# Two key lists of unequal length: 1536 and 2560 columns in place of 2048 and 2048

**Profile.** One profiled execution on the slowest core, in us unless ns is written; L12 is line 12 of the kernel. 1 busy time (PEld: TensorE's weight loads), 2 busy tenths in 40 slices (PEclk: granted clock), 3 DMA queues, 4 the chain that ended last, 5 costly groups with the idle time before them and its releaser, 6 DMA issues.

```text
span 2797.8 us, 22266 instructions
## 1 busy us (share of the span) xinstructions
PE 1005.1 (36%) x4867; PEld 677.9 (24%) x4867; DVE 2125.7 (76%) x4081; ACT 779.9 (28%) x1624; POOL 1205.9 (43%) x1234
## 2 busy tenths in 40 slices
PE   5777777499932110079633333341000000000000
PEld 3445545266621110046422222220000000000000
DVE  5999899999979994799588899895654313822888
ACT  3555555244421010034332322331100000000443
POOL 0000000000000003777777777777777777736740
PEclk8776677599965555589866666665555555555555
DMA  2222324992200002123212121214212112332676
GB/s 63 72 68 72 76 71 161 393 148 75 78 31 0 0 0 24 27 61 87 70 39 44 39 44 39 44 42 57 36 20 24 20 19 15 47 42 83 190 247 224
DMA packets 259502, 202.29 MB, mean 72 GB/s; under 512 B 101592, under 2 KB 207445, under 8 KB 258902
## 3 DMA queue, kind: packets, MB, share of 16 engines
q1 hardware_dynamic: 189766, 114.21, 17.7%
q0 software_dynamic: 46336, 44.61, 8.6%
q10 hardware_dynamic: 23314, 42.60, 4.7%
HBM read 94.51 MB, written 107.07 MB: 72 GB/s over the span
## 4 chain that ended last, share of the span: by engine, by line
POOL 38%; DVE 16%; issue 15%; PE 13%; DVEq 11%; DMA 3%; ACT 2%; SPq 0%; ACTq 0%; POOLq 0%
POOL sb_rows_g L782 36%; PE bank L1022 4%; DVE sb_xi L1677 4%; PE bank L1012 3%; DVEq L1693 3%; DVE sb_inv L1382 2%; DVEq L1413 2%; PE bank L938 2%; DVEq L1403 2%; DVE sb_xi L1684 1%; DVE sb_y_new L2170 1%; DVE sb_stats L1355 1%; DVE sb_y_new L2177 1%; DVEq L1408 1%; POOL sb_agg L782 1%
## 5 line engine op out<-in xcount | busy, mean ns | idle before, releaser
L782 POOL DMA_INDIRECT sb_rows_g<-scr_node,sb_srcs x1024 | 1001.6, 978 | 312.1 <-issue 312.1
L1684 DVE TENSOR_TENSOR sb_xi<-sb_xi 128x512 f32<-128x512 f32 (+2 forms) x852 | 427.5, 568 | 45.3 <-ACT sb_xi L1171 31.1
L1001 PE MATMUL bank<-sb_ident,sb_xi 128*128 128x128 f32 x448 | 99.3, 410 | 531.2 <-DVE sb_xi L1684 280.2
L782 POOL DMA_INDIRECT sb_hid_y<-scr_level,sb_row_at x8 | 7.9, 984 | 602.1 <-DVE sb_row_at L1441 599.9
L1677 DVE TENSOR_TENSOR sb_xi<-sb_xi 128x1024 f32<-128x1024 f32 (+2 forms) x258 | 243.5, 944 | 26.1 <-ACT sb_xi L1176 9.2
L1022 PE MATMUL bank<-sb_w,sb_hid_y 128*128 128x128 f32 x2048 | 262.6, 282 | 0.0
L1012 PE MATMUL bank<-sb_tnT_in,sb_w 128*128 128x512 f32 x512 | 241.3, 624 | 57.7 <-DVE sb_sinks L1789 33.5
L1678 DVE TENSOR_TENSOR sb_xi<-sb_xi 128x1024 f32<-128x1024 f32 (+2 forms) x258 | 246.0, 954 | 0.0
L1022 PEld LDWEIGHTS bank<-sb_w,sb_hid_y 128*128 128x128 f32 x2048 | 238.3, 192 | 29.0 <-issue 29.0
L1194 ACT ACTIVATE sb_hid_y<-bank,sb_b1c 128x512 f32<-128x512 f32 x256 | 163.6, 691 | 235.7 <-PE bank L1012 233.8
L1001 PEld LDWEIGHTS bank<-sb_ident,sb_xi 128*128 128x128 f32 x448 | 85.5, 216 | 543.3 <-DVE sb_xi L1684 286.6
(11 more groups left out here) (339 smaller groups left out, 2132.6 us busy)
## 6 DMA issues: line engine op xcount, KB each, us to landing
scr_expert_out<-sb_y_new ACTq DMA_DIRECT2D x64, 512.0 KB, 3.8
sb_y_in<-scr_expert_out SPq DMA_DIRECT2D x32, 1024.0 KB, 6.8
scr_state<-sb_zeros POOLq DMA_DIRECT2D x6, 4096.0 KB, 54.7
sb_rows_g<-scr_node,sb_srcs POOLq DMA_INDIRECT x1024
scr_state<-sb_state SPq DMA_DIRECT2D x16, 768.0 KB, 6.1
scr_tnT<-sb_tnT SPq DMA_DIRECT2D x34, 256.0 KB, 2.0
sb_tnT_in<-scr_tnT ACTq DMA_DIRECT2D x34, 256.0 KB, 2.6
sb_xa<-in_x SPq DMA_DIRECT2D x64, 128.0 KB, 2.5
```

The lines of the kernel that those rows point to most:

```text
L782: pool.indirect_dma_start(to, None, table, bass.IndirectOffsetOnAxis(ap=index, axis=0), **kw).then_inc(s, 16)
L1001: last = pe.transpose(bank[b][:, m * P:(m + 1) * P], src[:, (4 * b + m) * P:(4 * b + m + 1) * P], ident[:, :])
L1684: last = dve.tensor_tensor(vb[:, :, d, :, c], va[:, :, d, :, 0], va[:, :, d, :, 1], ALU.min if c == d else ALU.max)
```

**Old kernel.**

- time, median of 3 runs: 2801.37 us (2800.27 to 2801.69)
- profiled execution, span: 2797.8 us
- VectorE (DVE) busy: 2125.7 us, 76%
- GpSimd (POOL) busy: 1205.9 us, 43%
- TensorE (PE) busy: 1005.1 us, 36%
- ScalarE (ACT) busy: 779.9 us, 28%
- row gathers (POOL, L782, `sb_rows_g`): 1024, 978 ns each; 312.1 us idle ahead of them, all "issue"
- first and last half step that reads gathered rows (L1933): 1392.6 and 2467.4 us
- gathers issued at L782 from 1086 to 1393 us, and to 1418 us: 238, and 19 more

**Reference program.**

```python
# x: (4, 64, 64, 128); xi, r, w: 1x1 convolutions of the normalised x
x = x + sum(w * patches3x3(xi), axis=-1)
t = x.reshape(4, 4096, 128); tn = layernorm(t)   # M = 16384 nodes
# _forward(tn, edge_index, ...): edge_index (2, 524288), drawn from 0..32767
h = (x_flat @ W_gat).reshape(M, 4, 4)
a_src = (h * att_src).sum(-1); a_dst = (h * att_dst).sum(-1)
e = leaky_relu(a_src[src] + a_dst[dst], 0.2)       # one per edge and head, and a loop per node
ee = exp(e - segment_max(e, dst)[dst])
alpha = ee / (segment_sum(ee, dst)[dst] + 1e-16)
agg = segment_sum(h[src] * alpha, dst) + b_gat
scores = layernorm(agg).reshape(M, 4, 4).mean(1)
# softmax over the top 2 of 4 experts, each gelu(x @ W1 + b1) @ W2 + b2
out = t + sum(gate[e] * expert[e](tn))
```

**Patch.** Paired runs of 32 are split as before, but the minima are a stage of 2048 columns. That stage is sorted into runs of 128; the lowest 96 of each are list 0 (1536 columns), the 32 others join the maxima in list 1 (2560 columns). Rows of three or five units of 512 are merged by a network on whole units (`MERGES`), and then by nine passes inside the units. Exchanges go by units, 3 or 5, in place of quarters, and tables, searches and zeroed memory have the lists' own sizes. Of the 32 expert chunks 11 come ahead of the first exchange and 13 behind the search, in place of 14 and 10.

```diff
-EDGES = ALL_EDGES // LISTS
-COLS = EDGES // P
-LOG_E, LOG_C, LOG_RUN = 18, 11, 5
+UNIT = 512
+WAYS = (3, 5)
+COLS = tuple(w * UNIT for w in WAYS)
+EDGES = tuple(P * c for c in COLS)
+STAGE = ALL_COLS // 2
+LOG_E, LOG_C, LOG_RUN, LOG_UNIT = 18, 11, 5, 9
+LOG_CUT = 7
+KEPT = 96
+RUNS = STAGE >> LOG_CUT
...
-BLOCKS = COLS // LV
+BLOCKS = tuple(c // LV for c in COLS)
...
+ZERO_PARTS = 6
-EXPERT_CHUNKS = {-1: 14, 13: 10, 15: 1, 17: 1, 19: 1, 21: 1, 23: 1, 25: 1, 27: 2}
+EXPERT_CHUNKS = {-1: 11, 13: 13, 15: 1, 17: 1, 19: 1, 21: 1, 23: 1, 25: 1, 27: 2}
...
+MERGES = {
+    3: (("a0", "a1", "a0", "b1"), ("b1", "a2", "a1", "b2"), ("a0", "a1", "b0", "b1")),
+    5: (("a0", "a1", "a0", "b1"), ("a0", "a2", "a0", "b2"), ("a0", "a3", "a0", "b3"), ("a0", "a4", "b0", "b4"),
+        ("b1", "b3", "a1", "a3"), ("b2", "b4", "a2", "a4"), ("a1", "a2", "b1", "b2"), ("a3", "a4", "b3", "b4")),
+}
...
+        rest_at = LISTS * COLS[1]
+        list_bufs = [[xi[:, rest_at + k * COLS[0]:rest_at + (k + 1) * COLS[0]] for k in (0, 1)],
+                     [xi[:, k * COLS[1]:(k + 1) * COLS[1]] for k in (0, 1)]]
+        stage_bufs = [tmp_a[:, k * STAGE:(k + 1) * STAGE] for k in (0, 1)]
...
             def exchange(n):
-                src = list_bufs[n // EXCHANGES][key_before[n % EXCHANGES]]
-                for i, b in enumerate(QUARTERS):
-                    pe.wait_ge(phase_sorted, 4 * n + i + 1)
+                l = n // EXCHANGES
+                src = list_bufs[l][key_before[l][n % EXCHANGES]]
+                for b in range(parts_of(n)):
+                    pe.wait_ge(phase_sorted, parts_before(n) + b + 1)
+                    if b == 4:
+                        pe.wait_ge(y_taken, ROWS * expert_chunks(n)[0])
                     for m in range(4):
                         last = pe.transpose(bank[b][:, m * P:(m + 1) * P],
                                             src[:, (4 * b + m) * P:(4 * b + m + 1) * P], ident[:, :])
...
-            def compare(src, to, cmp_bit, dir_bit, quarter=None):
+            def compare(src, to, cmp_bit, dir_bit, part=None, down=False):
                 a, b = src, to
-                if quarter is not None and cmp_bit < LOG_C - 1:
-                    a, b = (z[:, quarter * QUARTER:(quarter + 1) * QUARTER] for z in (a, b))
+                if part is not None:
+                    a, b = (z[:, part * UNIT:(part + 1) * UNIT] for z in (a, b))
                 if dir_bit is None:
                     va, vb = halves(a, cmp_bit), halves(b, cmp_bit)
-                    if quarter is not None and cmp_bit == LOG_C - 1:
-                        va, vb = (z[:, :, :, quarter * QUARTER:(quarter + 1) * QUARTER] for z in (va, vb))
-                    dve.tensor_tensor(vb[:, :, 0], va[:, :, 0], va[:, :, 1], ALU.min)
-                    last = dve.tensor_tensor(vb[:, :, 1], va[:, :, 0], va[:, :, 1], ALU.max)
+                    dve.tensor_tensor(vb[:, :, 0], va[:, :, 0], va[:, :, 1], ALU.max if down else ALU.min)
+                    last = dve.tensor_tensor(vb[:, :, 1], va[:, :, 0], va[:, :, 1], ALU.min if down else ALU.max)
                 else:
                     cut = dict(d=2, m=1 << (dir_bit - 1 - cmp_bit), c=2, l=1 << cmp_bit)
                     va, vb = (z.rearrange("p (h d m c l) -> p h d m c l", **cut) for z in (a, b))
...
                                                      ALU.min if c == d else ALU.max)
                 return last
-            def merge(bufs, bits, dir_bit):
+            def merge(bufs, bits, dir_bit, parts):
                 for j in bits[:-1]:
                     compare(bufs[0], bufs[1], j, dir_bit)
                     bufs.reverse()
                     flush()
-                for quarter in QUARTERS:
-                    compare(bufs[0], bufs[1], bits[-1], dir_bit, quarter).then_inc(phase_sorted, 1)
+                for part in range(parts):
+                    compare(bufs[0], bufs[1], bits[-1], dir_bit, part).then_inc(phase_sorted, 1)
                 bufs.reverse()
+            def sort_ways(ways, slots, ops, ready=None):
+                placed = -1
+                for x, y, low, high in MERGES[ways]:
+                    if ready is not None and int(y[1]) > placed:
+                        placed = int(y[1])
+                        dve.wait_ge(act_placed, ready + placed + 1)
+                    flush()
+                    both = [(slots(high), ops[1]), (slots(low), ops[0])]
+                    for to, op in both:
+                        dve.tensor_tensor(to, slots(x), slots(y), op)
+                flush()
+            def sort_units(bufs, ways, ready=None):
+                a, b = bufs
+                sort_ways(ways, lambda at_: (a if at_[0] == "a" else b)[:, int(at_[1]) * UNIT:(int(at_[1]) + 1) * UNIT],
+                          (ALU.min, ALU.max), ready)
+                bufs.reverse()
+            def merge_kept(bufs, log_third):
+                for d in (0, 1):
+                    va, vb = (z.rearrange("p (h d w l) -> p h d w l", d=2, w=3, l=1 << log_third)[:, :, d] for z in bufs)
+                    sort_ways(3, lambda at_: (va if at_[0] == "a" else vb)[:, :, int(at_[1])],
+                              (ALU.min, ALU.max) if d == 0 else (ALU.max, ALU.min))
+                bufs.reverse()
+                for j in reversed(range(log_third)):
+                    for d in (0, 1):
+                        va, vb = (z.rearrange("p (h d m c l) -> p h d m c l", d=2, m=3 << (log_third - 1 - j), c=2,
+                                              l=1 << j)[:, :, d] for z in bufs)
+                        for c in (0, 1):
+                            dve.tensor_tensor(vb[:, :, :, c], va[:, :, :, 0], va[:, :, :, 1],
+                                              ALU.min if c == d else ALU.max)
+                    bufs.reverse()
+                    flush()
             def short_runs():
...
                         bufs.reverse()
                         flush()
                 pairs = halves(bufs[0], LOG_RUN)
-                for l, op in enumerate((ALU.min, ALU.max)):
-                    dve.tensor_tensor(list_bufs[l][0].rearrange("p (h l) -> p h l", l=1 << LOG_RUN),
+                for to, op in ((stage_bufs[0], ALU.min), (list_bufs[1][0][:, 0:STAGE], ALU.max)):
+                    dve.tensor_tensor(to.rearrange("p (h l) -> p h l", l=1 << LOG_RUN),
                                       pairs[:, :, 0], pairs[:, :, 1], op)
                 flush()
-            low_bits = list(reversed(range(LOG_C)))
+            low_bits = list(reversed(range(LOG_UNIT)))
             sorting = [list(bufs) for bufs in list_bufs]
-            def sort_runs(l):
-                bufs = sorting[l]
-                for k in range(LOG_RUN, LOG_C):
+            def keep_lowest():
+                bufs = list(stage_bufs)
+                for k in range(LOG_RUN, LOG_CUT + 1):
                     for j in reversed(range(k)):
                         compare(bufs[0], bufs[1], j, k)
                         bufs.reverse()
                         flush()
+                runs = bufs[0].rearrange("p (h d l) -> p h d l", d=2, l=1 << LOG_CUT)
+                kept = list_bufs[0][0].rearrange("p (h d l) -> p h d l", d=2, l=KEPT)
+                left = list_bufs[1][0][:, STAGE:].rearrange("p (h d l) -> p h d l", d=2, l=(1 << LOG_CUT) - KEPT)
+                over_ = (1 << LOG_CUT) - KEPT
+                dve.tensor_copy(kept[:, :, 0], runs[:, :, 0, 0:KEPT])
+                dve.tensor_copy(kept[:, :, 1], runs[:, :, 1, over_:])
+                dve.tensor_copy(left[:, :, 0], runs[:, :, 0, KEPT:])
+                dve.tensor_copy(left[:, :, 1], runs[:, :, 1, 0:over_])
+                flush()
+            def sort_kept():
+                bufs = sorting[0]
+                for log_third in range(LOG_UNIT - 3, LOG_UNIT):
+                    merge_kept(bufs, log_third)
                 dve.tensor_scalar(bufs[1], bufs[0], signs[:, 0:1], None, ALU.mult)
                 bufs.reverse()
                 flush()
-                merge(bufs, low_bits, None)
+                sort_units(bufs, WAYS[0])
+                merge(bufs, low_bits, None, WAYS[0])
+            def sort_rest():
+                bufs = sorting[1]
+                for k in range(LOG_RUN, LOG_UNIT):
+                    for j in reversed(range(k)):
+                        compare(bufs[0], bufs[1], j, k)
+                        bufs.reverse()
+                        flush()
+                for j in low_bits:
+                    compare(bufs[0][:, 0:STAGE], bufs[1][:, 0:STAGE], j, LOG_UNIT)
+                    compare(bufs[0][:, STAGE:], bufs[1][:, STAGE:], j, None, down=True)
+                    bufs.reverse()
+                    flush()
+                last_unit = bufs[0][:, STAGE:]
+                for k in (LOG_UNIT + 1, LOG_UNIT + 2):
+                    for j in reversed(range(k)):
+                        compare(bufs[0][:, 0:STAGE], bufs[1][:, 0:STAGE], j, k if k < LOG_C else None)
```

(110 more changed lines are left out.)

51 lines of the change are left out of this document (24 added, 27 removed).

**Effect.** Slower: a run takes 0.75% more time than it did.

The changed kernel took 2832.76 us in the median of 14 runs (2820.0 to 2838.23); the kernel before took 2809.61 us in the median of its 14 runs in the same comparison (2796.37 to 2833.06). The ratio is 1.0075, with a 95% interval from 1.0052 to 1.0097: slower by 0.75%, where 2731 us and a gain of 70 us had been forecast. Part of the spread comes from the convolution at the start, whose code is the same in all eight kernels of this study: the load of the edge list that stands behind it ended between 475.8 and 498.1 us in their profiles. Times inside the graph part are therefore told from the first row gather of each trace.

The account below looks back on a forecast made before the run. VectorE's sort of list 0 was taken to bound the time ahead of the gathers, GpSimd's 1024 row gathers the time behind; -95 us gained plus 25 given back made -70, so 2731 us, range 2695 to 2775.

Parts of the forecast that it names:

- 25 us given back: Behind the search: GpSimd stalls about 25 us, needing the first row buffer again about 30 us after it was read.
- The gain ahead of the gathers: List 0's sort and exchanges, before the first row gather: the gathers start 95 us earlier.
- 36 us less up to the first exchange: Sort of list 0: about 20 us less work, and VectorE no longer idle 17 us for TensorE's expert chunks.
- the 59: Exchanges of list 0: 28 passes of 1.9 us and seven merges of 20, near 200 us, so 59 less.
- What VectorE has to do more behind the search: List 1 on VectorE: sort 56 us longer but hidden, first scan about 54 us later, levels about 11 us longer.
- a first scan 54 us later against the gathers: Behind the search: three more expert chunks hold ScalarE, moving VectorE's first scan by about 54 us.
- 11 us more a level: Seven levels of list 1: each adds about 11 us to half steps; room grows as fast, the stall hardly.
- the case that merging five units costs each level 26 us and not 11: Levels of list 1: last sorting half step about 125 us late for GpSimd, time 2830 us; slower had chance 0.04.
- How late VectorE may be: GpSimd beside VectorE: four buffers hold four half steps, so GpSimd stalls only about 25 us.
- 30 us of room: Row buffers: GpSimd needs the first again about 30 us after it was read; room grows with each level.
- A constant 1.25 us a gather: Row gathers: GpSimd issues 1024 at one per 1.25 us, never held up in the kernel before.

**Why the forecast of a gain was wrong.**

The forecast was 70 us less: 95 us gained ahead of the gathers, 25 us given back. Measured were 23 us more by the medians, 20.5 by the two profiles. A batch is here the 64 row gathers of one half step, counted from 0.

- **The gain ahead of the gathers: right.** Forecast were 36 us less up to the first exchange and 59 us less in the exchanges, 95 in all. The traces show the first exchange 37 us earlier (34 of them in the sort of list 0, 3 ahead of it) and the exchanges 57 us shorter, and so the first row gather 94.4 us earlier, at 998.93 us in place of 1093.34. That the 59 came so near is in part luck: the terms given for it, 28 passes of 1.9 us and seven merges of 20 in place of 262 us, come to 193 and so to 69 less; VectorE was busy there for 209 us.
- **What VectorE has to do more behind the search: right in size.** Forecast: a sort of list 1 longer by 56 us, a first scan 54 us later against the gathers, because ScalarE is busy with 13 expert chunks, and 11 us more a level. Measured: 59 us (204 in place of 145), about 51 us from the end of the search to the first scan, and 47 us in four levels. The longer sort was not wholly hidden behind ScalarE, though: with 10 chunks behind the search in place of 13 VectorE waited for nothing, and its first half step still opened 28 us later than in the kernel before (204.4 us behind the search, not 176.0). The measured time is also close to the 2830 us that the forecast gave for the case that merging five units costs each level 26 us and not 11. That is chance: a level got some 12 us longer.
- **How late VectorE may be: wrong, and this is the step that failed.** The forecast took the four row buffers as the only tie between GpSimd and VectorE, and so 30 us of room that would grow with each half step. GpSimd's program is one sequence, and other instructions in it wait for VectorE sooner: a scatter behind batch 2, which VectorE prepares only behind its sort of list 1, and behind batches 4 and 6 the first fetch and the first store of the mended rows, sums that VectorE corrects two steps later. At these three the kernel before had 3.5, 11.8 and 4.5 us of room. It showed as no wait at all in the profile, which was read as room. GpSimd stood still for 42.5 us at the scatter and 16.4 at the store, 58.9 in place of the 25 forecast. At the buffers it never stood still: in the kernel before it came back to the first one 37 us after VectorE was done with it (not 30: 14 of the 257 gathers that the forecast counted at the gathers' line fetch other things), in the changed kernel 47 us (6.5 with the wait at the scatter taken away), and at batch 7 the buffer had been free for 101 us.
- **A constant 1.25 us a gather: wrong too.** Beside VectorE's wider passes the gathers took 1032 ns in the mean, not 978, with the same 0.30 us between them: 55 us in sum. Some 35 of them fell ahead of batch 7, where they only filled the time that GpSimd would otherwise have waited; the rest behind it, where nothing hides them.

**The main cause** is the third point: VectorE is late with what GpSimd's sequence needs, and that took back 92.9 of the 94.4 us gained. GpSimd cannot start batch 7 before VectorE has done half step 4 and mended the first rows. From the end of the search VectorE now takes 51 us more to its first scan (226.9 in place of 176.0: the sort ends 59 us later, and ScalarE is free another 22 us behind that, in place of 30) and 47 us more for the next four half steps, with a longer level in each: 98 us, of which the old room of 4.5 us is used first. From the first row gather to the first of batch 7 the changed kernel took 694.3 us, the kernel before 601.4. VectorE's work alone, made by repeating passes in the kernel before, about 58 us in the sort and 12.5 a level, with gathers of 979 ns, raised its time by a factor of 1.028 [1.0244, 1.0316], about 79 us, and put batch 7 off by 74.4 us; putting the three expert chunks back took 15.7 us of the changed kernel's 694.3 away. With the scatter prepared in the middle of the sort the changed kernel stayed at 1.0066 of before [1.0038, 1.0094], and 36.5 us of wait turned up at the fetch. Only when three levels of list 1 were taken one half step later as well, so that half step 4 had none, did the time fall, to 0.9992 [0.9968, 1.0016], with VectorE's work unchanged in sum. How much of the whole loss the longer gathers would make up if VectorE were never late was not measured.

The 0.75% itself is what comes behind that: from batch 7 to the last row the changed kernel takes 19.4 us more (789.7 in place of 770.3) without a wait on VectorE, all in batches 7 to 9, whose gathers took 1.08 to 1.10 us in place of 0.96 to 1.03; that is 64 x 0.31 = 20 us. With -1.5 us at batch 7, +19.4, and 2.5 us more from the last row to the end, the sum is, but for rounding, the 20.5 us by which the profiles differ.

The three expert chunks cost some 17 us behind the search and brought 32 ahead of it: with 14 and 10 of them the changed kernel took 1.0127 of before [1.0081, 1.0173], about 15 us more than with 11 and 13, though the intervals overlap.

The timelines of the changed and of the old kernel show the longer gathers, GpSimd between VectorE's instructions (start, length, engine), first beside passes of 1280 columns (new), then beside 1024 (old):

```profile
1389.90 1.26 POOL L808 DMA_INDIRECT sb_rows_g<-scr_node,sb_srcs  x1 [0.30 <-issue]
1390.26 1.49 DVE L1707 TENSOR_TENSOR sb_xi<-sb_xi 128x1280 f32<-128x1280 f32 x1
1391.46 1.09 POOL L808 DMA_INDIRECT sb_rows_g<-scr_node,sb_srcs  x1 [0.30 <-issue]
1391.82 1.49 DVE L1706 TENSOR_TENSOR sb_xi<-sb_xi 128x1280 f32<-128x1280 f32 x1
```

```profile
1324.08 0.95 POOL L782 DMA_INDIRECT sb_rows_g<-scr_node,sb_srcs  x1 [0.30 <-issue]
1324.16 1.23 DVE L1677 TENSOR_TENSOR sb_xi<-sb_xi 128x1024 f32<-128x1024 f32 x1
1325.30 1.28 DVE L1678 TENSOR_TENSOR sb_xi<-sb_xi 128x1024 f32<-128x1024 f32 x1
1325.33 0.94 POOL L782 DMA_INDIRECT sb_rows_g<-scr_node,sb_srcs  x1 [0.30 <-issue]
```

In the new kernel there is one gather to each instruction of 1.49 us, and it grows from 0.94 us to 1.09 and 1.26 to keep that step. In the old one two instructions take 2.49 us and two gathers 2.50, and the gathers keep their 0.94 us.

**What to carry to other kernels.**

An engine that never waits in the profile may still be a few microseconds from waiting: before work is moved beside it, list every instruction in its program that needs the other engine, in order, and compare the two times of each. Where two engines are coupled in that way, time gained ahead of both is kept only if the later engine's work up to the next meeting point does not grow; taking away one wait moves it to the next point. Work that has a late deadline should be placed by the deadlines of what stands beside it.

**What the runs showed of the hardware.**

The length of a gather that GpSimd issues depends on what VectorE runs at that time. Beside index searches and reductions with one input, and beside operations with one input in PSUM, it was 0.94 us, as with VectorE idle. Beside minimum and maximum with both inputs in SBUF it was 0.98 us in the mean at four instructions of 512 columns a pass, 0.94 to 0.95 for nearly all at two of 1024, 1.25 in the mean at four of 640 (alternating 1.17 and 1.33) and 1.09 to 1.26 at two of 1280. This fits the Trainium skill, "SBUF — State Buffer", section "Who interferes with whom": an instruction of VectorE with two SBUF inputs contends with one of GpSimd that reads SBUF, since its second input comes through an interface that both share. The trace agrees for these passes in so far as gathers get longer beside them; that a gather, whose indices lie in SBUF, counts as such an instruction of GpSimd is a reading that no run shows by itself. For 1024 columns it shows next to no loss.

How large the loss is went with the length of the whole pass here, and not with the columns of an instruction. In the six stretches looked at, two gathers go with one pass of minimum and maximum, each with the 0.30 us between them. A pass at 1024 columns takes 2.49 us, and a gather starts every 1.25 us. At 512 it takes 2.57 us, a gather every 1.29 us; at 1280, 2.98 and 1.49; at 640, 3.10 and 1.55. With two instructions of 1024 and two of 256 it takes 3.11 us, and the gathers are 1.16 and 1.33 us long, as at 640. With most passes of 1024 cut into 640 and 384 it takes 2.57 us, and the mean of all gathers is 984 ns. Why two gathers keep step with a pass, and what longer passes would do, was not tested.
